# Cross-attention and mixture-of-experts block: key masking, key bias and two layer norms move between engines

### What does this kernel compute?

```python
x = x + _L0_xattn_ref(_layernorm(x), ctx, ctx, pad_mask, sub_mask, Wq, bq, Wk, bk, Wv, bv)
x = x + _L0_ffn_ref(_layernorm(x), Ws1, bs1, Ws2, bs2, We1, be1, We2, be2, Wr, br)

# attention
q = query @ Wq.T + bq;  k = key @ Wk.T + bk;  v = value @ Wv.T + bv      # 16 heads, d = 16
att = where(mask == 0, -1e9, q @ k.T / sqrt(d));  out = softmax(att) @ v
# feed-forward
ys = geglu(xf @ Ws1 + bs1) @ Ws2 + bs2
top_val, top_idx = top_k((xf @ Wr + br) / 1.5, 2);  w = softmax(top_val)
y = ys + sum of w[e] * (geglu(xf @ We1[e] + be1[e]) @ We2[e] + be2[e]) over the row's two experts
```

### What was edited?

The keys are no longer written plain and then spread. ScalarE writes the two masked high parts straight from the product, with the mask as a scale, and VectorE the two masked low parts (product times mask minus high part). The key bias is added in the product by one more matmul for each half, of a selector (`sel_k`) and the bias table. The second norm's subtraction and multiplication go from GpSimd to VectorE, between the maximum and the subtraction of the last softmax unit of a pair; GpSimd still forms 1/sqrt. GpSimd now does the first norm ahead of the context split, and the second norm's 1/sqrt between them. In the prologue x is transposed before the first key step, VectorE does the first norm of pair 0, and the bias table is made earlier.

```diff
-    FIRST = ["k", "xT", "q", "v"]
+    FIRST = ["xT", "k", "q", "v"]
...
+    def keys_of(km, a):
+        return km[:, a, :, :, :].rearrange("p r b t -> p (r b t)")
...
# TensorE, projection step
                                 last = pe_.matmul(ps[:, r * 256:(r + 1) * 256], w[:, c, cols], t[:, c, :],
-                                                  start=n == 0, stop=n == 5)
+                                                  start=n == 0, stop=s == "q" and n == 5)
                                 n += 1
+                        if s == "k":
+                            if first and r == 0:
+                                pe.wait_ge(bias_ready, 1)
+                            last = pe_.matmul(ps[:, r * 256:(r + 1) * 256], bias_tab[:, cols], sel_k[:, :],
+                                              start=False, stop=True)
...
# TensorE, scores
-                                              q[par][rows, r, b * P:(b + 1) * P], k[par][rows, b, r, :, :],
+                                              q[par][rows, r, b * P:(b + 1) * P], k[par][rows, :, r, b, :],
...
-                    pe.wait_ge(k_spread, p + 2)
...
# ScalarE
-                    out, bias = (q_hi[par], bqs) if s == "q" else (k_hi, bks)
+                elif s == "k":
+                    for a, col in ((0, C_EVEN), (1, C_ODD)):
+                        last = act.activation(keys_of(km_hi[par], a), ps[:, :], ACT.Identity, scale=const[:, col:col + 1])
+                    last.then_inc(xb_hi, 1)
...
# VectorE
+            ve.wait_ge(ln1_rs, 1)
+            for b in range(2):
+                last = vec.tensor_scalar(xn1[:, b, :], x_all[:, b * D:(b + 1) * D], mv1[:, b, 0:1], rs1[:, b:b + 1],
+                                         ALU.subtract, ALU.mult)
+            last.then_inc(xn1_ready, 1)
+            tables()
...
-                    lo, hi, bias = (q_lo[par], q_hi[par], bqs) if s == "q" else (k_lo, k_hi, bks)
+                    for a, col in ((0, C_EVEN), (1, C_ODD)):
+                        last = vec.scalar_tensor_tensor(keys_of(km_lo[par], a), ps[:, :], const[:, col:col + 1],
+                                                        keys_of(km_hi[par], a).bitcast(f32), ALU.mult, ALU.subtract)
...
-                softmax_shift(p * 4 + 3, 3, p * 2 + 1)
+                softmax_max(p * 4 + 3, 3, p * 2 + 1)
+                if not first:
+                    ln2_apply(p - 1)
+                softmax_add(p * 4 + 3, 3)
...
# GpSimd
-            spread_keys(0)
...
-            spread_keys(1)
+            normalise_x(2)
             split_ctx(2)
-            normalise_x(2)
             for p in range(1, PAIRS - 1):
                 if p + 2 < PAIRS:
+                    normalise_x(p + 2)
+                rstd(ln2_var, ln2_rs, mv2, ve2, rs2, p - 1, pstep2)
+                if p + 2 < PAIRS:
                     split_ctx(p + 2)
-                    normalise_x(p + 2)
-                spread_keys(p + 1)
...
-                normalise_rows(p - 1)
```

More of the change, by code:

```diff
@@ L35 @@
 VW = 2 * HD
-ROWS = E + 2
-SHARED_ROW, V_ROW = E, E + 1
+ROWS = E + 3
+SHARED_ROW, V_ROW, K_ROW = E, E + 1, E + 2
 C_ID, C_UP = 0, P
@@ L50, with build @@
 REGIONS = E + 1
-def build(nc, x_d, ctx_d, pad_d, sub_d, wq_d, wk_d, wv_d, bq_d, bk_d, bias_d, bst_d, tab_d, ws1_d, ws2_d, w1_d,
+def build(nc, x_d, ctx_d, pad_d, sub_d, wq_d, wk_d, wv_d, bq_d, bias_d, bst_d, tab_d, ws1_d, ws2_d, w1_d,
           w2_d, wr_d, br_d, const_d, out_d):
@@ L152, in build @@
     q_lo = [put(f"q_lo{i}", [P, 2, 256], f32r, low) for i in range(2)]
-    k_hi = put("k_hi", [P, 2, 256], f32r, low)
-    k_lo = put("k_lo", [P, 2, 256], f32r, low)
+    sel_k = put("sel_k", [P, 256], f32r, low)
     km_hi = [put(f"km_hi{i}", [P, 2, 2, 2, P], f32r, low) for i in range(2)]
@@ L167, in build @@
     bqs = put("bqs", [P, 2], f32, wk1)
-    bks = put("bks", [P, 2], f32, wk1)
     sub_b = put("sub_b", [P, S], i32, wk1)
@@ L252, in build @@
         "masks_ready", "wk_hi", "wq_hi", "wv_hi", "wk_lo", "wq_lo", "wv_lo"))
-    bias_cut_done, bias_ready, cut_ready, c_hi, c_split, k_spread = map(sem, (
-        "bias_cut_done", "bias_ready", "cut_ready", "c_hi", "c_split", "k_spread"))
+    bias_cut_done, bias_ready, cut_ready, c_hi, c_split = map(sem, (
+        "bias_cut_done", "bias_ready", "cut_ready", "c_hi", "c_split"))
     scores_ready, shifted, maxed, exp_done, pt_ready, pt_copied, pv_done, normed = map(sem, (
@@ L299, in build @@
     HI = ["k", "q", "xT"]
-    FIRST = ["k", "xT", "q", "v"]
+    FIRST = ["xT", "k", "q", "v"]
     HI_FIRST = [s for s in FIRST if s in HI]
-    first_bank = [ps_x[:, :], ps_s[:, 0, :], ps_s[:, 1, :], ps_t[:, 1, :]]
+    first_bank = [ps_s[:, 0, :], ps_x[:, :], ps_s[:, 1, :], ps_t[:, 1, :]]
+    def keys_of(km, a):
+        return km[:, a, :, :, :].rearrange("p r b t -> p (r b t)")
     MASK_A = 2
@@ L618, in _ @@
                     pe.wait_ge(wv_lo, 1)
-                    pe.wait_ge(bias_ready, 1)
                 step(s, 0, 0, n, None, True)
@@ L686, in pair @@
                     pe.wait_ge(xb_free, len(FIRST) - 1)
-                    pe.wait_ge(k_spread, 1)
                     scores(p, par, 0)
@@ L950, in _ @@
             sc.dma_start(wk_raw[:, :, :], wk_d.rearrange("(c p) n -> p c n", p=P)).then_inc(wk_in, 16)
-            sc.dma_start(bks[:, :], bk_d).then_inc(misc_in, 16)
             sc.dma_start(bqs[:, :], bq_d).then_inc(misc_in, 16)
@@ L961, in step @@
                                    ACT.Identity).then_inc(xb_hi, 1)
-                elif s in "qk":
-                    out, bias = (q_hi[par], bqs) if s == "q" else (k_hi, bks)
+                elif s == "q":
                     for r in range(2):
-                        last = act.activation(out[:, r, :], ps[:, r * 256:(r + 1) * 256], ACT.Identity,
-                                              bias=bias[:, r:r + 1])
+                        last = act.activation(q_hi[par][:, r, :], ps[:, r * 256:(r + 1) * 256], ACT.Identity,
+                                              bias=bqs[:, r:r + 1])
+                    last.then_inc(xb_hi, 1)
+                elif s == "k":
+                    for a, col in ((0, C_EVEN), (1, C_ODD)):
+                        last = act.activation(keys_of(km_hi[par], a), ps[:, :], ACT.Identity, scale=const[:, col:col + 1])
                     last.then_inc(xb_hi, 1)
@@ L1001, in _ @@
             act.activation(wqh[:, :, :], wq_raw[:, :, :], ACT.Identity).then_inc(wq_hi, 1)
-            sc.wait_ge(misc_in, 32)
+            sc.wait_ge(misc_in, 16)
             for n, s in enumerate(FIRST):
-                if s == "xT":
+                if s == "k":
                     sc.wait_ge(wv_in, 16)
                     act.activation(wvh[:, :, :], wv_raw[:, :, :], ACT.Identity).then_inc(wv_hi, 1)
+                    sc.wait_ge(const_in, 16)
                 step(s, 0, n, None, True)
-            sc.wait_ge(const_in, 16)
             act.activation(upper_b[:, :], const[:, C_UP:C_UP + P], ACT.Identity)
@@ L1051, in pair @@
                     exp(p * 4, 0)
-                    sc.wait_ge(k_spread, 1)
                     put("k")
@@ L1059, in pair @@
                     prob_copy(prev, 1)
-                    sc.wait_ge(k_spread, p + 1)
                     put("k")
@@ L1238, in _, with tables @@
             vec.memset(ones_b[:, :], 1.0)
+            def tables():
+                ve.wait_ge(const_in, 16)
+                for t, row, n in ((sel_v, V_ROW, P), (sel_s, SHARED_ROW, P), (sel_k, K_ROW, 256)):
+                    vec.tensor_scalar(t[:, :], const[0:P, C_ROW:C_ROW + 1].broadcast_to([P, n]), float(row), None,
+                                      ALU.is_equal)
+                ve.wait_ge(bias_in, 16)
+                vec.tensor_scalar(bias_cut[:, :], bias_raw[:, :], const[0:P, C_LOB:C_LOB + 1], None, ALU.mult)\
+                    .then_inc(bias_cut_done, 1)
+                ve.wait_ge(bias_cut_done, 1)
+                vec.tensor_tensor(bias_tab[:, :], bias_raw[:, :], bias_cut[:, :].bitcast(f32), ALU.subtract)\
+                    .then_inc(bias_ready, 1)
             ve.wait_ge(x_in, 16)
@@ L1244, in _ @@
             vec.tensor_tensor(wql[:, :, :], wq_raw[:, :, :], wqh[:, :, :].bitcast(f32), ALU.subtract).then_inc(wq_lo, 1)
+            ve.wait_ge(ln1_rs, 1)
[4 more added lines that the diff above has]
+            tables()
+            ve.wait_ge(misc_in, 16)
             def step(s, par, idx, hi_idx, bank, first=False):
@@ L1251, in step @@
                                       xTh1[:, :, :].bitcast(f32), ALU.subtract).then_inc(xb_free, 1)
-                else:
-                    lo, hi, bias = (q_lo[par], q_hi[par], bqs) if s == "q" else (k_lo, k_hi, bks)
-                    for r in range(2):
-                        last = vec.scalar_tensor_tensor(lo[:, r, :], ps[:, r * 256:(r + 1) * 256], bias[:, r:r + 1],
-                                                        hi[:, r, :].bitcast(f32), ALU.add, ALU.subtract)
+                elif s == "q":
+                    for r in range(2):
```

(22 more changed lines are left out.)

### Where does the old version spend its time?

How to read it: one execution, slowest core, us unless ns; L and a number is a source line. 1 busy time by engine, 2 the same in 40 slices (tenths; PEclk the granted TensorE clock), 3 DMA queues, 4 the chain that set the end, 5 groups by cost and what they waited for, 6 DMA issues and landing times.

```text
span 671.3 us, 14069 instructions
## 1 busy us (share of the span) xinstructions
PE 586.3 (87%) x4060; PEld 480.4 (72%) x4061; DVE 435.0 (65%) x968; ACT 281.1 (42%) x637; POOL 431.9 (64%) x465
## 2 busy tenths in 40 slices
PE   5669849593969797879999999999999999999995
PEld 4547536472746577767888788878888788889995
DVE  5567554454557697766667676767677667765677
ACT  2245434352534573324444444444444444444332
POOL 6667192838263887879989398497889386000773
PEclk9879797877779799979999999999999999999998
DMA  8930606063638143336645434543655331100444
GB/s 279 397 147 1 235 1 235 18 217 118 258 114 311 63 154 115 118 118 220 208 159 185 139 140 140 178 166 125 219 184 175 125 114 50 39 24 26 123 136 118
DMA packets 47907, 98.91 MB, mean 147 GB/s; under 512 B 4736, under 2 KB 23808, under 8 KB 47872
## 3 DMA queue, kind: packets, MB, share of 16 engines
q0 software_dynamic: 10976, 47.72, 21.5%
q1 hardware_dynamic: 36192, 50.41, 21.5%
q10 hardware_dynamic: 704, 0.33, 0.2%
HBM read 57.15 MB, written 39.19 MB: 144 GB/s over the span
## 4 chain that ended last, share of the span: by engine, by line
PE 60%; POOL 18%; DMA 8%; DVE 6%; issue 4%; SPq 3%; ACT 1%; POOLq 0%; DVEq 0%; ACTq 0%
PE ps_s L787 28%; PE ps_o L820 9%; DMA c_raw<-in_ctx 8%; PE ps_o L821 5%; PE ps_s L749 4%; PE ps_t L797 3%; POOL km_lo L1876 2%; POOL km_hi L1876 2%; POOL xn L1844 2%; POOL xn2p L1856 2%; POOL rows_in L1933 2%; POOL rs L1796 2%; PE ps_s L797 1%; PE ps_x L808 1%; POOL ring L1808 1%
## 5 line engine op out<-in xcount | busy, mean ns | idle before, releaser
L787 PE MATMUL ps_s<-ring,xTh 128*128 (+1 forms) x516 | 153.5, 419 | 0.5 <-DVE xTl L1632 0.5
L787 PEld LDWEIGHTS ps_s<-ring,xTh 128*128 128x128 f32 x516 | 89.3, 191 | 14.7 <-DVE xTl L1632 0.8
L1618 DVE TENSOR_TENSOR ag<-ps_s,up_bias 128x512 f32<-128x512 f32 x129 | 89.0, 690 | 13.0 <-PE ps_s L787 8.9
L1808 POOL TENSOR_TENSOR ring<-stage,ring 128x512 fp32r<-128x512 f32 x76 | 95.7, 1293 | 1.1
L820 PE MATMUL ps_o<-ring,hTh 128*128 x258 | 95.7, 408 | 0.7 <-issue 0.7
L787 PE MATMUL ps_s<-ring,xTl 128*128 (+1 forms) x258 | 81.0, 395 | 0.0
L2046 POOL DMA_INDIRECT gath<-rows_out,idx_out x32 | 31.0, 969 | 65.7 <-DMA rows_out<-y_row 56.3
L821 PE MATMUL ps_o<-ring,hTl 128*128 x258 | 72.2, 280 | 0.0
L1623 DVE TENSOR_TENSOR ag<-ag,ps_s 128x256 f32<-128x256 f32 x129 | 54.3, 421 | 16.1 <-ACT ps_s L1106 0.5
L1106 ACT ACTIVATE ps_s<-ag 128x256 f32<-128x256 f32 x129 | 50.2, 389 | 32.7 <-DVE ag L1618 31.3
L978 ACT ACTIVATE probT<-ps_t 128x512 f32<-128x512 f32 x64 | 37.8, 597 | 55.9 <-PE ps_t L579 55.9
(11 more groups left out here) (246 smaller groups left out, 1300.2 us busy)
## 6 DMA issues: line engine op xcount, KB each, us to landing
rows_in<-y_row SPq DMA_DIRECT2D x8, 3328.0 KB, 12.3
stage<-in_w POOLq DMA_DIRECT2D x12, 1536.0 KB, 6.8
stage<-in_w POOLq DMA_DIRECT2D x12, 768.0 KB, 5.4
up_bias<-in_bias POOLq DMA_DIRECT2D x12, 768.0 KB, 4.9
xrow<-rows_in SPq DMA_DIRECT2D x43, 128.0 KB, 2.6
rows_out<-y_row SPq DMA_DIRECT2D x43, 128.0 KB, 1.7
c_raw<-in_ctx SPq DMA_DIRECT2D x8, 256.0 KB, 10.8
xn_all<-xn2p SPq DMA_DIRECT2D x8, 256.0 KB, 2.6
```

The source lines that it names most:

```text
L787: last = pe_.matmul(ps_s[:, i, :], x[:, c, :], weights(place, off + c * 2 * HR + i * 2 * D, 2 * D), start=n == 0, stop=n == 5)
L1618: vec.tensor_tensor(ag[i][:, :, :].rearrange("p a n -> p (a n)"), ps_s[:, i, :], bias, ALU.add)\
L1808: last = pool.tensor_tensor(lo_ap[:, c:c + PIECE], src[:, c:c + PIECE], hi_ap[:, c:c + PIECE].bitcast(f32), ALU.subtract)
```

### How fast was the old version?

| | before |
|---|---|
| median of 3 runs | 673.09 us |
| profiled execution, its own time | 673.19 us |
| its span | 671.3 us |
| mean granted TensorE clock | 0.933 |
| busy: PE, DVE, ACT, POOL | 87%, 65%, 42%, 64% |

### Faster or slower?

The kernel now needs 3.2% less time.

The kernel after takes 650.34 us (median of 10 runs, 649.04 to 652.22), the kernel before 671.49 us (median of 10, 670.16 to 675.79): a ratio of 0.968, 95% interval 0.9659 to 0.9701, or 21 us less. The profiled execution after took 648.75 us, its span is 646.9 us, the mean granted clock 0.947. The two spans differ by 24.4 us, 3.3 us more than the medians: the profiled execution before was 1.7 us slower than its median, the one after 1.6 us faster.

The account below looks back on a forecast made before the run. The prediction took a loop through GpSimd, SyncE and the context load to bound the pairs; four pairs at 6.4 us give 26 us, with the start about 30 us in all, from 673 to 643 us, between 631 and 659.

Parts of the forecast that it names:

- The main cause: Pair stage, 50 to 200 us: one loop through GpSimd's second norm, save, fill, context load and split limits, 30.7 us a pair.
- both moves: Pair stage: spreading off GpSimd (6.2 us a pair) and the second norm's xn2p made on VectorE in mid-pair open the loop.
- the new length of a pair: Pair stage after the change: about 24.3 us a pair instead of 30.7, so four pairs give 26 us.
- TensorE's own order of work: Pair stage, the next limit once the loop opens: 30.7 - 7.2 = 23.5 us a pair.
- the added work on the path: In a pair: of added bias matmuls, VectorE norm operations and wider key parts, 0.6 to 1 us lies on the path.
- The start: Before the four pairs: 1 to 2 us less waiting, up to 6 us less key spreading, some 2 us taken back by the prologue.
- From there on the work only shifts: Behind the pair stage: no further gain or loss, leaving about 30 us in all.
- The other side: Pairs: VectorE's in-order stream waits for GpSimd's rstd, 6 to 7 us more for each of five, near 682 us; slower by over 1%: 0.04.

### Why was the prediction right, and where it was off?

**The main cause was named rightly.** The forecast was 643 us, between 631 and 659; 650.3 came, a gain of 21 us where about 30 had been forecast. Before the change a pair of sequences was bound by a loop, not by an engine: GpSimd did the second norm last; only then did SyncE save its rows, issue a 3.3 MB zero fill and, behind the fill, the next context load, which took 10.8 us to land; and GpSimd stood waiting for that load before it could go on. The number that shows it: with only the fill issued ahead of the save, and every engine doing the same work as before, the load landed in 3.2 us, pairs 2 to 5 fell from 31.3 to 26.4 us each, and the kernel took 652.0 us instead of 671.7. The change got 650.3 us from it by opening the same loop in another way: its pairs 2 to 5 take 26.3 us. Its load still takes 10.8 us, but it is there before GpSimd needs it, so that GpSimd no longer waits for it in these pairs (0 us instead of 53.7), and TensorE's wait for the second norm's rows fell from 7.0 to 2.2 us a pair.

**The loop did not need both moves.** The forecast gave the opening of the loop to two moves together: the key spreading leaves GpSimd, and the second norm goes to VectorE. The second alone does not open it: with only that the kernel took 662.7 us, since the norm's 1/sqrt still stood behind the load, the split and 6.2 us of spreading on GpSimd, and the loop stayed closed at 28.1 us. And it is not needed: with everything in the change but that move the kernel took 646.9 us, 3.4 us less than with it. There the spreading gone from GpSimd, and the first norm done ahead of the split, were enough to open the loop; these two were not tried apart.

**The term that was mis-sized is the new length of a pair.** The forecast put it at 24.3 us: TensorE's own order of work at 23.5 us (the 30.7 us of the loop less TensorE's wait of 7.2 us), and 0.6 to 1 us of the added work on the path. It measured 26.3 us, so four pairs gave 20.2 us instead of 26. The step that failed is that the second norm costs VectorE 0.9 us, mostly in idle time. None of it fell into idle time: it stands between two softmax operations, and TensorE waited 2.2 us a pair for its rows and 1.1 us for their eviction, which comes behind the next two VectorE operations. And it took 1.96 us in a typical pair, as GpSimd split a context at that very moment and held VectorE up. When GpSimd was made to wait for VectorE's norm before it split, the norm took 0.73 us and the two waits of TensorE fell from 3.3 to 2.4 us a pair; so the hold-up was about a third of them, and the norm's place in VectorE's order is the rest.

That kernel took 641.2 us and its pairs 2 to 5 took 23.8 us each, both close to the forecast, but not by the forecast's sum. The forecast took TensorE's busy time in a pair as fixed, and the same 866 matmuls took 90.4 us at a granted clock of 0.86 in the change and 84.5 us at 0.93 with the hold-up gone; without these 5.9 us the pairs would have stayed at 25.3 us (an estimate from these rows). By the Trainium skill, page "TensorE: Matmul & The Clock Gate", section "What's actually happening", the gate's default is throttled and activity releases it; the trace agrees in direction: idle time 14.6 us beside clock 0.86, 10.8 us beside 0.93.

**The start was a little better than forecast.** For the prologue, the first pair and pair 1 the forecast had 5 to 6 us net, and 7.0 us came (5.5 and 1.5). The 5.5 us come with the new prologue and the keys written without GpSimd: pair 1 began at 42.3 to 44.9 us in the kernels that have both, and at 46.7 to 48.4 us in those that have neither, so some 2 us of it are scatter. Which of the two gave how much was not tried.

**"From there on the work only shifts" was not quite so.** Behind the pairs 3.7 us were given back, 3.3 of them in the 43 expert slots, on operations that the change does not touch: 316.0 us instead of 312.7. With three or seven short instructions more at the start of VectorE's stream the same slots took 314.2 and 314.3 us, though on another chip. The cause is open. From pair 6 to the experts 0.9 us were gained, where the forecast had none.

**The other side did not come.** The forecast's way to a slower kernel was VectorE waiting for GpSimd's 1/sqrt. In the change it waited 0.2 us for it in four pairs; with the 1/sqrt behind the spreading, in the kernel with only the second norm moved, it waited 11.8 us in four pairs. VectorE can be made to wait so; in the change GpSimd does the 1/sqrt ahead of the split and the weight conversions, and the norm hardly waits.

### What carries over to other kernels?

When several engines and a queue wait for one another in a ring, follow the ring once around in the chain of waits, and look first for its cheapest link: here swapping two DMA issues was worth nearly as much (19.8 us) as a change to four engines (21.2 us), since a small load stood behind a large fill that nobody was waiting for. After opening a ring by moving work, look at what the moved operation runs beside in its new place: a 0.4 us operation on VectorE lasted 1.43 us next to one of GpSimd's, and one wait that kept them apart gave 9 us, a good part of it by the clock. And do not take TensorE's busy time in a stage with waits as a floor: here it was lower in the kernels with less waiting, at a higher granted clock.

### What did the runs show of the hardware that was not expected?

- A VectorE `tensor_scalar` of 128x256 float32, SBUF to SBUF, took 0.41 us alone and 1.43 us when it met a 1.26 us GpSimd subtraction, in five pairs out of five.
- A 256 KB load took 10.8 us to land (median of eight) behind a 3.3 MB transfer on the same issuing engine, and 3.2 us when that transfer had been issued earlier.
- A loop of identical instructions took 312.6 to 313.0, 314.2 to 314.3 or 315.9 to 316.0 us for 43 slots, in programs that differ in VectorE's instructions ahead of it; the cause is open.
